# First stage of a macaron block: where the powers, the norm shift, the rank products, the exponentials and the slot table's copy stand in their engines' queues

**Trace summary.** How to read it: one execution, slowest core, us unless ns; L and a number is a source line. 1 busy time by engine, 2 the same in 40 slices (tenths; PEclk the granted TensorE clock), 3 DMA queues, 4 the chain that set the end, 5 groups by cost and what they waited for, 6 DMA issues and landing times.

```text
span 2329.5 us, 57721 instructions
## 1 busy us (share of the span) xinstructions
PE 2157.9 (93%) x22468; PEld 1898.9 (82%) x22468; DVE 1353.0 (58%) x3312; ACT 1006.8 (43%) x2149; POOL 1173.8 (50%) x911
## 2 busy tenths in 40 slices
PE   6759999999999997899999999839999999999998
PEld 5749998999999996677777777628999999999997
DVE  7745555555555553578778887645555555555553
ACT  4434444434343432445555555524434444444342
POOL 4754777654545343222344443454777744444443
PEclk9999999999999999999999999859999999999999
DMA  8532444443434333112112121223444443434332
GB/s 339 194 107 69 86 106 86 102 92 92 91 88 97 83 77 82 56 39 75 40 58 76 58 76 40 94 78 92 102 87 104 90 100 86 98 88 97 88 79 33
DMA packets 138440, 211.52 MB, mean 91 GB/s; under 512 B 34092, under 2 KB 114544, under 8 KB 132080
## 3 DMA queue, kind: packets, MB, share of 16 engines
q0 software_dynamic: 57344, 69.21, 17.7%
q1 hardware_dynamic: 80912, 139.72, 17.4%
HBM read 138.13 MB, written 72.88 MB: 91 GB/s over the span
## 4 chain that ended last, share of the span: by engine, by line
PE 52%; DVE 4%; issue 3%; ACT 1%; DMA 0%; another core or an unknown queue 0%; POOL 0%; POOLq 0%; SPq 0%; DVEq 0%; ACTq 0%
PE bank L666 16%; PE bank L655 15%; PE bank L748 10%; PE bank L836 3%; PE bank L869 2%; PE bank L804 1%; PE bank L644 1%; PE bank L819 1%; PE bank L854 1%; PE bank L908 1%; PE bank L766 1%; DVE aw L1806 0%; DVE xnl L1780 0%; DVE rt L1794 0%; DVE lnr_mv L1447 0%
## 5 line engine op out<-in xcount | busy, mean ns | idle before, releaser
L1144 ACT ACTIVATE h<-bank 128x512 f32<-128x512 f32 x512 | 306.1, 598 | 857.2 <-PE bank L655 705.3
L1715 DVE CAST hh<-h 128x512 fp32r<-128x512 f32 x512 | 236.9, 463 | 706.6 <-ACT h L1144 591.8
L666 PE MATMUL bank<-w2h,hh 128*128 128x256 f32 x2048 | 583.3, 285 | 3.1 <-ACT yb L1162 3.1
L666 PE MATMUL bank<-w2h,hl 128*128 128x256 f32 x2048 | 580.7, 284 | 0.0
L666 PE MATMUL bank<-w2l,hh 128*128 128x256 f32 x2048 | 580.3, 283 | 0.0
L655 PE MATMUL bank<-xh,w1h 128*128 128x512 f32 x1024 | 408.1, 399 | 5.0 <-DVE xl L1702 4.2
L666 PEld LDWEIGHTS bank<-w2h,hh 128*128 128x128 f32 x2048 | 391.7, 191 | 22.1 <-ACT yb L1162 3.9
L655 PE MATMUL bank<-xl,w1h 128*128 128x512 f32 x1024 | 406.6, 397 | 0.0
L666 PEld LDWEIGHTS bank<-w2l,hh 128*128 128x128 f32 x2048 | 392.0, 191 | 16.3
L655 PE MATMUL bank<-xh,w1l 128*128 128x512 f32 x1024 | 401.1, 392 | 0.0
L666 PEld LDWEIGHTS bank<-w2h,hl 128*128 128x128 f32 x2048 | 391.7, 191 | 0.0
(11 more groups left out here) (211 smaller groups left out, 3263.1 us busy)
## 6 DMA issues: line engine op xcount, KB each, us to landing
stg<-in_L_ffn_w SPq DMA_DIRECT2D x64, 1024.0 KB
xb<-acc SPq DMA_DIRECT2D x9, 1024.0 KB, 7.3
xa<-in_L_attn_x SPq DMA_DIRECT2D x8, 1024.0 KB, 14.2
xn_rows<-xa SPq DMA_DIRECT2D x8, 1024.0 KB
xn_rows<-xn_r SPq DMA_DIRECT2D x8, 1024.0 KB
xr<-acc SPq DMA_DIRECT2D x7, 1024.0 KB
out_rows<-xr SPq DMA_DIRECT2D x7, 1024.0 KB
slot_table<-pay,idx POOLq DMA_INDIRECT x256
```

The source lines that it names most:

```text
L666: last = pe.matmul(o, a[:, fj, s], c[:, fj, :], start=(fj == 0 and n == 0 and (end or t % 2 == 0)), stop=(fj == FJ - 1 and n == 2), skip_g ...
L1144: act.activation(h32[fj % 2][:], bank[fj % 2][:], ACT.Gelu_apprx_tanh).then_inc(f.gelu, 1)
L1715: dve.tensor_copy(hh[:, fj, :], h32[fj % 2][:]).then_inc(f.hh, 1)
```

**Old kernel.**

| what | value |
|---|---|
| time, median of 3 | 2332.59 us |
| profiled execution, its time and its span | 2331.33 us, 2329.5 us |
| PE busy | 2157.9 us (93%) |
| DVE busy | 1353.0 us (58%) |
| ACT busy | 1006.8 us (43%) |
| POOL busy | 1173.8 us (50%) |
| mean granted clock of TensorE | 0.979 |

**Computes.**

```python
x = x + 0.5 * ffn(layernorm(x), router_w, w1, w2, bias)
x = x + attn(layernorm(x), ...)
x = x + 0.5 * ffn(layernorm(x), router_w, w1, w2, bias)

def ffn(x, router_w, w1, w2, bias):      # 8192 tokens, 8 experts, top 2, capacity 1024
    scores = softmax(xf @ router_w)
    weights, experts = top_k(scores, 2)
    for k in range(2):
        # per expert: its first 1024 tokens, in order of token
        y = scatter(gelu(gather(xf, experts[:, k]) @ w1[e]) @ w2[e])
        out = out + y * weights[:, k]
    return out + bias
```

**Patch.** On GpSimd three powers are issued before the wait for the slot table, and each later one between the third and fourth scatter of the batch three before it. On VectorE the norm shift of batch b + 2 stands before the wait for the rank products of batch b. On ScalarE the exponential of a batch stands before the last eviction of the next batch. On TensorE the rank products of batch 0 stand right behind batch 1's last transposes, and those of batches 1 to 6 before the next batch's last logits. On SyncE the copy that fills the slot table is issued behind the first store.

```diff
@@ block.sync @@
             biased_store(0)
+            sp.dma_start(slot_d[0], slots_in).then_inc(S0.slot0, 16)
             biased_store(1)
-            sp.dma_start(slot_d[0], slots_in).then_inc(S0.slot0, 16)
             biased_store(2)
@@ block.gpsimd @@
-            FIRST = range(NT)
-
-
-            power(R[0], ln0[0], 0)
-            power(R[0], ln0[1], 1)
+            for b in range(3):
+                power(R[0], ln0[b], b)
             pool.wait_ge(S0.slot0, 16)
             for b in range(B):
-                if b + 2 < B:
-                    power(R[0], ln0[b + 2], b + 2)
-                scatter(0, b, FIRST)
+                scatter(0, b, range(3))
+                if b + 3 < B:
+                    power(R[0], ln0[b + 3], b + 3)
+                scatter(0, b, range(3, NT))
@@ block.tensor @@
             for b in range(B):
                 for j in range(NT // 2):
                     first_turn(b, j)
+                    if b == 1 and j == NT // 2 - 1:
+                        first_counts(0)
                     if j >= 1:
                         first_logits(b, j - 1)
+                if b >= 2:
+                    first_counts(b - 1)
                 first_logits(b, NT // 2 - 1)
-                if b >= 1:
-                    first_counts(b - 1)
             first_counts(B - 1)
@@ block.scalar @@
                     if j >= 1:
                         first_evac(b, j - 1)
-                first_evac(b, NT // 2 - 1)
                 if b >= 1:
                     exponents(R[0], b - 1)
+                first_evac(b, NT // 2 - 1)
             exponents(R[0], B - 1)
@@ block.vector, first_places @@
                 did(dve.tensor_tensor(kt(sel[:, 2, :]), kt(sel[:, 1, :]), red[:, 3, :].unsqueeze(1).to_broadcast([P, TOPK, NT]), ALU.mult))
+                if b + 2 < B:
+                    norm_shift(S, ln0[b + 2], b + 2)
                 dve.wait_ge(S.cnt, b + 1)
@@ block.vector @@
                 slot_entries(0, b)
-                if b + 2 < B:
-                    norm_shift(R[0], ln0[b + 2], b + 2)
```

**After the run.** The kernel needs nearly the same time, 0.42% less.

| | before | after |
|---|---|---|
| time, median of 20 runs each | 2332.89 us | 2321.95 us |
| profiled execution, its time and span | 2331.33, 2329.5 us | 2327.33, 2325.5 us |
| mean granted clock there | 0.979 | 0.975 |
| first scatter | 39.28 us | 36.17 us |
| last scatter ends | 148.07 us | 137.91 us |

The ratio of the times is 0.9958, interval 0.9949 to 0.9967: 9.8 us faster (7.7 to 11.9); the two medians of the table lie 10.9 us apart. Forecast were 13.6 us.

A forecast was written before the change was run, and what follows sets the result against it. GpSimd's scatters bound the first stage, then TensorE sets the pace. Waits 11.3 us plus earlier start 2.7 give 14, less half a microsecond for powers; 2332.6 less 13.6 is 2319.0 us, range 2311 to 2326.

The forecast's parts named there:

- what ends the stage: First stage: the last of GpSimd's 64 scatters lets the row tables be read, at 149.32 us; the rest waits for that.
- a circle: First stage, 14.7 us per batch through VectorE's late norm shift; the change cuts it to about 12.8, below GpSimd's own 13.
- the wait for batch 6: GpSimd's 5.18 us wait at 127.95 us, summed with four of 1.9 us; less usual gaps, 11.3 us to gain.
- the earlier start: Start of GpSimd's scatters: first indices about 2.7 us sooner, as products no longer stand behind two rounds of logits.
- powers beside VectorE's large add: GpSimd among the scatters: a power meeting the add takes 3.79 us instead of 1.7; half a microsecond taken off.
- The other side: Later low TensorE clock stretch, slices 28 and 29, grows half a slice: 15 us more, about 2334 us with the gain.

**Why the forecast was right in its direction and range, and where its steps failed.**

**Right: what ends the stage.** The forecast took GpSimd's 64 scatters as the chain that sets the end, and its waits for indices as what could go. They went in batches 2 to 5: a batch takes 13.1 us instead of 14.7, as forecast (13). The table loads moved from 149.32 to 139.16 us, and the whole kernel by 9.8 us (7.7 to 11.9). That is the main cause of the measured gain: GpSimd starts 3.1 us sooner and no longer stops for indices in the batches where it used to wait 1.9 us. The forecast gave 0.60 to a gain of over 0.5%; it is 0.42% (0.33 to 0.51).

**Not told apart: which part of the change does it.** The forecast told a circle: VectorE waits for the rank products of a batch, only then computes the norm shift of the batch two ahead, and that shift starts the work at whose end the next products stand. It opened the circle by moving the shift and the products together, with no share for either. The shift's move is not needed. With the shift put back alone the tables were loaded at 139.13 us, as with it moved, and the kernel was as fast (ratio to before 0.9960 against 0.9958). With only the rank products and exponentials moved, in the kernel before, the tables came at 141.77 us: 7.55 of 10.16 us. With these two put back and the shift left early the batches were nearly as short (13.1 to 13.5 us), but the kernel was not faster than before by its interval (0.9974 to 1.0005). So most of the gain is that of the products' place; the shift's early place is spare, and in company with GpSimd's old order of powers it even costs: tables at 152.05 us, 2.7 us later than before the change.

**Mis-sized: the wait for batch 6.** The sum counted five waits, four of 1.9 us and one of 5.2. The last did not go: 5.22 us after the change, 5.18 before. This term of 4.9 us was the largest error: its terms add up to 13.5 us (not 13.6), and 10.16 came at the tables. The two waits are alike in length only. Before the change GpSimd had 2.8 us less to do ahead of batch 6 than in the batches before it (no power, and no scatter beside VectorE's large add), and the indices came 15.17 us after those of batch 5, close to the usual 14.7; the last eviction of batch 7 started 1.2 us after the recorded end of its transposes:

```profile
119.27 1.09 PE L597 MATMUL bank<-cst,xa 128*128 128x128 f32 x4
```

```profile
121.55 0.60 ACT L1110 ACTIVATE xrT<-bank 128x512 f32<-128x512 f32 x1 [3.00 <-PE bank L597]
```

After the change VectorE waited for late signals of TensorE, not for work: the last transposes of batch 7 were recorded from 105.90 to 106.99 us, and their eviction on ScalarE started at 114.64 us. Moving batch 6's products further ahead, moving the second table's copy away, and holding back three 1 MB stores all left the wait at 5.0 to 5.3 us. With small operations between GpSimd's last five scatters of batch 5 the same eviction started at 107.25 us and the indices came 5.65 us sooner, in one execution. They came at 111.06 us, and in the changed kernel GpSimd is through with batch 5 at 112.54 us; so, as an estimate from these two figures, the late signals cost the whole term of 4.9 us. The change itself had made GpSimd's run unbroken (13 scatters from 96.03 to 112.54 us), where it had been 8 between two waits.

**Right in size: the earlier start.** Forecast 2.7 us, measured 3.1. Not all of it is the products' place: with the products and exponentials moved alone the indices were there at 34.65 us, but the first scatter started at 37.07 us, right behind the third power, which had waited for the copy of the slot table. In the changed kernel it started at 36.17 us, once the indices were there (34.95 us).

**A term that came to nothing: powers beside VectorE's large add.** Half a microsecond was taken off for powers that meet the add. In batches 3 to 7 they did not meet it: they took 1.68 to 1.78 us, since a scatter went before them and took the meeting (1.97 us instead of 0.97, as before the change). The third power did meet it, 3.51 us, in time that waited anyway. Each power that met the add ended 1.5 us after the add's end, and each such scatter 0.85 us after it. By the Trainium skill, page "SBUF — State Buffer", section "SBUF: two separate sides", VectorE and GpSimd share one pair of ports as an exclusive lock, and between a VectorE instruction with two inputs in SBUF and a GpSimd operation that reads there, the one that starts first keeps the other out until it ends. For the powers the trace agrees: 3.51 and 3.80 us beside the add, 1.69 away from it.

**Not forecast: the first gather.** The first transposes of the expert layer moved by 8.33 us only, 1.8 less than the tables: the first gather took 2.68 us instead of 1.11. VectorE splits the layer's weights in two halves of 2.8 us then, and standing beside that split is not enough: the gather did so before the change too, and there it took 1.11 us. In three executions (the changed kernel, the one with the shift put back, the one with the products moved alone) it began inside the second half or less than 0.4 us ahead of it, and took 2.68, 3.46 and 4.09 us, ending 0.94 us after that half each time. In the others it took 1.06 to 1.21 us, and with batch 6's products further ahead the first transposes came 10.2 us sooner than before. So the loss hangs on where the split falls; why the second half holds the first gather, and not the later ones, stays open.

**The other side: hardly.** The forecast feared a longer stretch of low clock. The page of the profile has that stretch in slices 26 and 27, not 28 and 29, and they show 8 and 5 tenths before and after. Slice 16 shows 8 tenths where it had 9: TensorE's pause ahead of the attention now falls there. In the profiled execution the attention from 50 us behind its first load took 536.2 us at a mean clock of 0.97, 531.2 us at 0.99 before, so a small part of that other side came in it. It does not show in the medians: the kernel gained 9.8 us (7.7 to 11.9) where the first layer began 8.3 us sooner, and the range of 20 executions, 2317.55 to 2330.90 us, stays below the median before.

**What to carry to other kernels.**

Where a loop over batches runs round several engines, write the circle down with each wait's length, and look for every edge that could open it: here two could, and the simplest (issue the small product that all wait for ahead of the large pieces) brought 7.5 of the 10.2 us by itself. A wait that stands at the loop's end, where the pattern changes, is a term of its own: ask what ends it there before it is summed with the others. And an engine that is freed of its waits turns into an unbroken stream: look at what the others do beside it, as here TensorE's signals came late.

**What the runs showed of the hardware that was not expected.**

Deep in a long run of indirect DMAs on GpSimd, signals from TensorE reach ScalarE and VectorE late: 7.65 us for the last transposes of batch 7 (recorded from 105.90 to 106.99 us, reader at 114.64 us), and for the rank products 7.2 us in the variant with them further ahead (106.80 plus 0.59 us, reader at 114.56 us). The reader's wait is then put down to "remote". In all six kernels with a run of 13 scatters the last eviction of batch 7 started 5.6 to 8.2 us after the recorded end of its transposes; there at least nine scatters of the run had started by then. Where only four, six and seven scatters had started since GpSimd's last wait or power it was 0.04, 1.2 and 3.3 us (the changed kernel with the powers' old order, the kernel before, and the kernel before with only products and exponentials moved), and with the pauses 0.67 us. The six readers started 1.9 to 2.3 us after the run's end (in the changed kernel 112.54 and 114.64 us), but the third eviction in the changed kernel started in mid-run, at 108.89 us. In batches 3 to 6 of the changed kernel the same eviction started just after GpSimd had come to its power; in the variant with the stores held back it started up to 1.3 us ahead of it (79.47 and 80.74 us), so the power is not what lets it go.

```profile
94.53 0.60 ACT L1110 ACTIVATE xrT<-bank 128x512 f32<-128x512 f32 x1 [3.54 <-PE bank L595]
```

```profile
94.16 1.68 POOL L387 TENSOR_TENSOR ln_rs<-ln_rv,cst 128x8 f32<-128x8 f32 x1
```

The weight transposes behind the stage fit this. VectorE's first fourteen parts follow each other evenly up to 128.4 us, eight scatters into the run of 16 of batches 6 and 7; later ones start up to 2.1 us apart. In the variant with pauses eight of the same parts took 1.96 us together, when GpSimd was two to four scatters into its next run:

```profile
134.32 0.29 DVE L1693 TENSOR_TENSOR wTl<-bank,wTh 128x128 fp32r<-128x128 f32 x1 [1.81 <-issue]
135.72 0.29 DVE L1693 TENSOR_TENSOR wTl<-bank,wTh 128x128 fp32r<-128x128 f32 x1 [1.11 <-ACT wTh L1129]
137.84 0.29 DVE L1693 TENSOR_TENSOR wTl<-bank,wTh 128x128 fp32r<-128x128 f32 x1 [1.83 <-issue]
```

```profile
121.97 1.96 DVE L1699 TENSOR_TENSOR wTl<-bank,wTh 128x128 fp32r<-128x128 f32 x8 [0.23 <-issue]
```

What in the chip holds the signals stays open: TensorE's ends are modelled in the profile, so the runs do not tell whether its pieces end late or only their signals arrive late.
